# A two-layer video kernel: layer 1's norm in one GpSimd pass, idle matmuls and half band rows in the first phase, new engine orders

### What does this kernel compute?

```python
# x: 4 videos x 8 frames x 56 x 56 positions x C = 96 channels, float32
# layer 0
x = x + L0_conv(_ln_c(x))        # w_f, w_ft; two depthwise convs in space (3x3, 5x5), two in time (3, 5),
                                 # gelu and gates, means; q * mod * mod_t; projection w_proj
t = t + L0_ffn(_ln_t(t))         # 96 -> 384 -> 96, relu; fp8 products, fp16 results
# layer 1
x = x + L1_conv(_ln_c(x))        # depthwise 5x5: gate = conv * alpha + bias; gate * xn + xn
t = t + L1_ffn(_ln_t(t))

def _ln_c(v, eps=1e-6):
    m = mean(v, axis=-1); s = var(v, axis=-1)
    return (v - m) / sqrt(s + eps)
```

### What does the change do?

Four things are altered. (1) Band matrices 0 and 1 are stored once for half of the positions, 392 elements wide instead of 336, and phase B loads each as two DMAs of 56 partitions from shifted columns. (2) In the first `rows1` TensorE runs `warm`: matmuls 512 columns wide into a bank that nobody reads, 12 in turn 3 and 2 in each later turn. (3) Layer 1's norm becomes one GpSimd pass, x * rstd; mean * rstd is formed per row in a small tile and subtracted where phase G copies a channel. (4) The first `rows1`, the last `rows1` and all `rows2` get new orders for PE, ACT, DVE, POOL and SP. The tile `st_sd` is gone (`st_rstd` is used in place), and six one-column constants share a tile.

```diff
-    band_s = [nc.dram_tensor(f"band_s{i}", (C, POS, KC), F32).ap() for i in range(3)]
+    band_s = [nc.dram_tensor(f"band_s{i}", (C, W, KC + W), F32).ap() for i in range(2)]
+    band_s += [nc.dram_tensor("band_s2", (C, POS, KC), F32).ap()]
...
+            def band_half_part(i, q, side):
+                lo, mid = GROUP * q, W // 2
+                edges = [(w, 1, EDGES[w]) for w in EDGES if w // mid == side]
+                for w, count, strip in edges + [(max(2, mid * side), mid - 2, INNER)]:
+                    src = bass.AP(tensor=strip_s.tensor, offset=((3 * lo + i) * STRIPS + strip) * STRIP + W - 1 - w,
+                                  ap=[[3 * STRIPS * STRIP, GROUP], [-1, count], [1, KC + W]])
+                    sp.dma_start(band_s[i][lo:lo + GROUP, w:w + count, :], src).then_inc(s_band[q], 16)
...
+            def load_s(dst, i, k, done):
+                for r in range(2):
+                    at = W * (1 - r)
+                    sp.dma_start(dst[W * r:W * (r + 1)], band_s[i][k, :, at:at + KC]).then_inc(done, 16)
...
-                        sp.dma_start(b_w0[:, j, :], band_s[0][k + 4]).then_inc(b_w0_in[j], 16)
+                        load_s(b_w0[:, j, :], 0, k + 4, b_w0_in[j])
...
+            def warm(count):
+                for _ in range(count):
+                    nc.tensor.matmul(ps[:, F_TR, 0:4 * TP], tmean[:], ident[:].unsqueeze(1).to_broadcast([TP, 4, TP]), start=True, stop=True)
...
+                def turn_first(k, f, a):          # TensorE, first rows1
+                    if 3 <= k < R:
+                        warm(12 if k == 3 else 2)
+                    a(t_ctx, k - 2, 0)
+                    a(tr_a, k - 1, 1)
+                    a(t_ctx, k - 2, 1)
+                    a(q, k - 1, 0)
+                    a(s_ctx, k - 1, 0)
+                    a(q, k - 1, 1)
+                    a(s_ctx, k - 1, 1)
+                    a(tr_a, k, 0)
...
+                def turn_last(k, f, a):           # VectorE, last rows1
+                    f(res, k, 0)
+                    f(bn_f, k + 5)
+                    f(res, k, 1)
+                    f(relu, k + 2, 1)
+                    f(rstd_f, k + 5)
+                    f(yb, k + 1, 0)
+                    f(h8, k + 2, 1)
+                    f(relu, k + 3, 0)
+                    f(yb, k + 1, 1)
...
-            def centre_d(n):
-                r = n % R
+            def scale_d(n):
+                r, i = n % R, nD.slot + n % 2
+                after(pool, nD.rstd, n + 1)
+                nc.gpsimd.tensor_tensor(d_mr[:, :, r], moment(i, 1), st_rstd[:, i, :], ALU.mult).then_inc(nD.centred, 1)
                 after(pool, c_trt, 2 * (n - r + min(R - 1, (T * C * (r + 1) - 1) // (TT * CG))) + 2)
                 if T * C * (r + 1) > spare:
                     after(pool, c_qm_done, 2 * (n - r) + 2 * R)
-                norm_centre(pool, nD, n, x_row(n), xn1[:, :, r, :])
-
-            def scale_d(n):
                 after(pool, nD.centred, n + 1)
-                norm_scale(pool, nD, n, xn1[:, :, n % R, :], xn1[:, :, n % R, :])
+                norm_scale(pool, nD, n, x_row(n), xn1[:, :, r, :])
...
-                    c(centre_d, k - 3)
+                    c(scale_d, k - 6)
+                    f(scale_f, k)
                     f(centre_f, k + 1)
-                    c(scale_d, k - 3)
-                    f(scale_f, k + 1)
...
-                        nc.gpsimd.tensor_copy(g_x[:, (j + 3) % DEEP], xn1[:, :, :, bass.ds(k + 3, 1)].rearrange("p t k o -> p t (k o)")).then_inc(g_x_in, 1)
+                        nc.gpsimd.tensor_tensor(g_x[:, (j + 3) % DEEP], xn1[:, :, :, bass.ds(k + 3, 1)].rearrange("p t k o -> p t (k o)"), d_mr[:], ALU.subtract).then_inc(g_x_in, 1)
```

More of the change, by code:

```diff
@@ L115, in metaformer @@
     tmean = place("tmean", [TP, TP], F32)
[L116 to L119, removed]
+    cols = place("cols", [POS, 6], F32)
+    ones, alpha, gate_bias, gate_bias1, eps_c, eps_t = (cols[:, i:i + 1] for i in range(6))
     w1q = [place(f"w1q{i}", [C, HID], FP8) for i in range(2)]
@@ L124, in metaformer @@
     stats = place("stats", [POS, 4, T // 2, 6], F32)
-    st_sd = place("st_sd", [POS, 4, T], F32)
-    eps_c = place("eps_c", [POS, 1], F32)
-    eps_t = place("eps_t", [POS, 1], F32)
     st_rstd = place("st_rstd", [POS, 4, T], F32)
@@ L189, in metaformer @@
     c_wh = place("c_wh", [CG + 1, T, C], F32)
+    d_mr = place("d_mr", [POS, T, ROW_PAIRS], F32)
     end.append(cursor[0])
@@ L311, in norm_sd @@
             after(act, s.stats, n + 1)
-            nc.scalar.activation(st_sd[:, i, :], moment(i, 2), ACT.Sqrt, bias=eps[:], scale=1.0 / C).then_inc(s.sd, 1)
+            nc.scalar.activation(st_rstd[:, i, :], moment(i, 2), ACT.Sqrt, bias=eps[:], scale=1.0 / C).then_inc(s.sd, 1)
         def norm_rstd(dve, s, n):
@@ L316, in norm_rstd @@
             after(dve, s.sd, n + 1)
-            nc.vector.reciprocal(st_rstd[:, i, :], st_sd[:, i, :]).then_inc(s.rstd, 1)
+            nc.vector.reciprocal(st_rstd[:, i, :], st_rstd[:, i, :]).then_inc(s.rstd, 1)
         def norm_centre(pool, s, n, src, dst):
@@ L409, in band_s_part @@
                     sp.dma_start(band_s[i][lo:lo + n, W * r + w:W * r + w + count, :], src).then_inc(done, 16)
+            def band_half_part(i, q, side):
[5 more added lines that the diff above has]
+                    sp.dma_start(band_s[i][lo:lo + GROUP, w:w + count, :], src).then_inc(s_band[q], 16)
             def band_part(part):
-                q, i, r = part // 4, part // 2 % 2, part % 2
+                q, i, side = part // 4, part // 2 % 2, part % 2
                 band_t_part(q, part % 4)
-                band_s_part(i, s_band[q], GROUP * q, GROUP, r)
+                band_half_part(i, q, side)
+            def load_s(dst, i, k, done):
+                for r in range(2):
+                    at = W * (1 - r)
+                    sp.dma_start(dst[W * r:W * (r + 1)], band_s[i][k, :, at:at + KC]).then_inc(done, 16)
             def load_x(n):
@@ L444, in turn @@
                     a(store_q, k - 2)
-                    if v == 0 and 0 <= k + 2 < 24:
+                def turn_first(k, f, a):
+                    a(load_x, k + 1)
+                    a(store_q, k - 2)
+                    if 0 <= k + 2 < 24:
                         band_part(k + 2)
-                turns1(v, 8, 8, turn)
+                def turn_last(k, f, a):
+                    f(store_out, k)
+                turns1(v, 8, 8, turn_first if v == 0 else turn_last if v == VIDEOS else turn)
             def video(v, first):
@@ L453, in video @@
                     for q in range(C // GROUP):
-                        sp.wait_ge(s_band[q], 16 * 24)
+                        sp.wait_ge(s_band[q], 16 * 16)
                 def phase_b(k, j, live):
@@ L465, in phase_b @@
                         sp.dma_start(b_wt[:, j], band_t[k + 4]).then_inc(b_wt_in[j], 16)
-                        sp.dma_start(b_w1[:, j, :], band_s[1][k + 4]).then_inc(b_w1_in[j], 16)
+                        load_s(b_w1[:, j, :], 1, k + 4, b_w1_in[j])
                 channels(sp, C, 4, phase_b)
@@ L642, in turn, with turn_first, turn_last @@
                     f(tr_f, k + 3, 0)
-                turns1(v, 8, 8, turn)
+                def turn_first(k, f, a):
+                    if 3 <= k < R:
[8 more added lines that the diff above has]
+                    a(tr_a, k, 0)
+                def turn_last(k, f, a):
+                    f(y, k - 2, 0)
+                    f(hid, k, 0)
+                    f(tr_f, k + 1, 0)
+                    f(y, k - 2, 1)
+                    f(hid, k, 1)
+                    f(tr_f, k + 1, 1)
+                turns1(v, 8, 8, turn_first if v == 0 else turn_last if v == VIDEOS else turn)
             def rows2(v):
                 def turn(k, f, c):
[L648 to L663, removed]
+                    f(hid, k - 5, 0)
+                    c(tr_s, k - 2, 1)
+                    f(tr_f, k - 5, 1)
+                    c(proj, k - 3, 0)
+                    c(tr_t, k - 2, 0)
+                    c(proj, k - 3, 1)
+                    f(y, k - 6, 0)
+                    c(tr_t, k - 2, 1)
+                    c(mod_s, k - 2, 0)
+                    f(hid, k - 5, 1)
+                    c(mod_t, k - 2, 0)
+                    f(tr_f, k - 4, 0)
+                    c(tr_s, k - 1, 0)
+                    f(y, k - 6, 1)
+                    c(mod_s, k - 2, 1)
+                    c(mod_t, k - 2, 1)
                 turns2(v, 8, 8, turn)
@@ L687, in phase_b @@
                                          start=True, stop=True).then_inc(b_t1, 1)
-                        pe.wait_ge(b_w0_in[b], START + 4 * C * v + 4 * (k + 3 - b) + 16)
+                        pe.wait_ge(b_w0_in[b], START + 8 * C * v + 8 * (k + 3 - b) + 32)
                         pe.wait_ge(b_sx_in, START + n + 4)
@@ L696, in phase_b @@
                         nc.tensor.matmul(ps[:, 2, 0:NT], b_wt[:, b, TPITCH:TROW], g1t[:, u, :], start=True, stop=True).then_inc(b_t2, 1)
```

(72 more changed lines are left out.)

### Where does the old version spend its time?

The page is one execution under the profiler, slowest core; times in us unless marked ns, Lnnn a source line. Parts: engine busy times, 40 slices in busy tenths (PEclk is TensorE's granted clock), DMA queues, the critical chain, the costliest instruction groups (busy, mean ns, idle before and its releaser), DMA issues.

```text
span 4301.8 us, 102789 instructions
## 1 busy us (share of the span) xinstructions
PE 3944.6 (92%) x28288; PEld 3453.6 (80%) x28288; DVE 3270.6 (76%) x8872; ACT 3109.8 (72%) x6238; POOL 2159.3 (50%) x2354
## 2 busy tenths in 40 slices
PE   5999999979899999998899999998899999998976
PEld 4789997769678998777777998876777999776944
DVE  2335667987996666997897665998899566798798
ACT  1337776874897776884798776886599777687477
POOL 1114554664663554665554554565565455465543
PEclk9859999989999999998899999998999999998955
DMA  7854445414444443223344443222444444221412
GB/s 213 245 152 138 138 132 157 119 48 129 109 123 129 140 138 85 72 62 100 103 117 122 139 140 107 76 71 67 114 120 117 141 139 128 74 71 47 125 39 52
DMA packets 594261, 487.97 MB, mean 113 GB/s; under 512 B 349001, under 2 KB 572362, under 8 KB 593866
## 3 DMA queue, kind: packets, MB, share of 16 engines
q1 hardware_dynamic: 593962, 484.17, 40.7%
HBM read 404.21 MB, written 137.31 MB: 126 GB/s over the span
## 4 chain that ended last, share of the span: by engine, by line
PE 56%; DVE 29%; issue 6%; ACT 3%; DMA 3%; SPq 1%; POOL 1%; DVEq 0%; ACTq 0%; POOLq 0%
PE ps L675 30%; DVE f_h L974 8%; DVE stats L303 6%; PE ps L565 3%; DVE spat L988 3%; PE ps L686 3%; PE ps L696 3%; PE ps L707 3%; PE ps L550 3%; PE ps L557 3%; DVE f_y L984 3%; DVE c_prod L1008 2%; DVE c_prod L1013 2%; DMA out_dram<-spat 2%; PE ps L533 2%
## 5 line engine op out<-in xcount | busy, mean ns | idle before, releaser
L675 PE MATMUL ps<-b_sx,b_w 112*112 112x216 f32 (+1 forms) x4608 | 931.2, 352 | 34.5 <-DMA b_w<-band_s 34.2
L675 PEld LDWEIGHTS ps<-b_sx,b_w 112*112 112x112 f32 x4608 | 820.6, 179 | 73.1 <-issue 36.1
L760 ACT ACTIVATE f_h<-ps 128x1344 f16<-128x1344 f32 x448 | 577.9, 1290 | 103.6 <-PE ps L525 95.9
L325 POOL TENSOR_TENSOR f_x<-f_xn,st_rstd 112x768 fp8e5<-112x768 f32 x224 | 338.4, 1511 | 393.5 <-issue 233.3
L974 DVE TENSOR_SCALAR f_h<-f_h,b1q 128x448 f16<-128x448 f16 x1344 | 527.9, 446 | 3.3 <-ACT f_h L760 3.2
L1198 POOL TENSOR_TENSOR p2t<-g2t,second 128x196 f32<-128x196 f32 x384 | 230.4, 600 | 577.0 <-ACT g2t L881 576.4
L675 PE MATMUL ps<-g1s,b_w 112*112 112x216 f32 (+1 forms) x2304 | 488.7, 348 | 0.0
L321 POOL TENSOR_TENSOR f_xn<-spat,stats 112x768 f32<-112x768 f32 x224 | 416.6, 1860 | 123.8 <-DVE stats L303 120.9
L1075 DVE TENSOR_REDUCE second<-ps 112x224 f32 (+1 forms) x384 | 150.3, 391 | 430.4 <-ACT ps L883 430.4
L765 ACT ACTIVATE f_h<-f_h 128x1344 fp8e5<-128x1344 f16 x336 | 443.1, 1320 | 19.6 <-DVE f_h L974 19.6
L533 PEld LDWEIGHTS ps<-w2q,f_h 128*112 128x112 fp8e5 x5376 | 365.0, 145 | 88.1 <-issue 47.6
(11 more groups left out here) (109 smaller groups left out, 9715.6 us busy)
## 6 DMA issues: line engine op xcount, KB each, us to landing
b_w<-band_s SPq DMA_DIRECT2D x1152, 147.0 KB, 2.2
b_wt<-band_t SPq DMA_DIRECT2D x384, 144.0 KB, 2.2
band_s<-strip_s SPq DMA_DIRECT2D x36, 1092.0 KB, 7.7
a_x<-in_x_dram SPq DMA_DIRECT2D x112, 336.0 KB, 3.2
q_scratch<-second SPq DMA_DIRECT2D x112, 336.0 KB, 3.3
second<-q_scratch SPq DMA_DIRECT2D x112, 336.0 KB, 3.1
c_x<-in_x_dram SPq DMA_DIRECT2D x224, 168.0 KB, 2.3
out_dram<-spat SPq DMA_DIRECT2D x112, 336.0 KB, 3.2
```

Source lines behind the costliest of these rows:

```text
L325: nc.gpsimd.tensor_tensor(dst, src, wide(st_rstd[:, s.slot + n % 2, :]), ALU.mult, **cast).then_inc(s.normed, 1)
L675: mm = nc.tensor.matmul(o[:, :, lo:hi], w[:, POS * (1 - off):POS * (2 - off)], rhs(lo + off, hi + off), start=(i == 0), stop=(i == 2))
L760: nc.scalar.activation(f_h16[:, h], ps[:, 0:HB, 0:HALF], ACT.Copy).then_inc(sF[l].h16, 1)
```

### How long did it take before?

| | before |
|---|---|
| median of 3 runs (lowest, highest) | 4333.4 us (4333.36, 4344.89) |
| profiled execution: its time, its span | 4303.6 us, 4301.8 us |
| busy share PE / DVE / ACT / POOL | 92% / 76% / 72% / 50% |
| chain that ended last, by engine | PE 56%, DVE 29%, issue 6%, ACT 3%, DMA 3% |
| `band_s<-strip_s` DMA issues of a whole inner strip | x36, 1092.0 KB each, 7.7 us to landing |
| `a_x<-in_x_dram`, `q_scratch<-second` | x112 each, 336.0 KB |
| GpSimd: FFN centre pass `f_xn` (L321); layer 1 scale pass `second` (L325) | 1860 ns x224 (f_xn), 1653 ns x112 (scale, second) |

### What was expected?

The prediction took TensorE at the lower clock, then DMA, to bound the first phase, and VectorE rows2 and the last rows1. Savings of 46, 22, 6 and 4 us made 78 us, so 4255 us; range 4210 to 4300 us.

### Faster or slower?

The edit saved 3.8% of the run time.

The changed kernel takes 4165.4 us (median of 4 runs, 4160.61 to 4183.41) against 4337.05 us (4333.36 to 4344.89) before, a ratio of 0.9616 with a 95% interval of 0.9586 to 0.9645. That is 172 us faster, and outside the forecast range. The profiled execution took 4160.6 us (span 4159.0 us), 143 us less than the profiled one of before.

The account below looks back on a forecast made before the run.

Parts of the forecast that it names:

- Rows2: All four rows2: 0.2 us less per row pair, 22 us in 112, plus 6 us in the drains.
- except where GpSimd slows VectorE: In rows2, the exception to the centre pass being off the path: estimated at 0.2 us per row pair, 22 us in 112.
- The 1.5 us forecast for each drain: At the end of each rows2: 1.5 us saved in each of four drains, 6 us together.
- Last rows1: The last rows1, bound by VectorE at 186 of 198 us: the same operations in another order give perhaps 4 us.
- First phase: First rows1: a higher TensorE clock and half band rows save 56 us, less about 10 us for twelve wide matmuls: about 46.
- The price of a row pair on TensorE: First rows1 at the raised clock: about 5.8 us per row pair, plus roughly 1.7 us for two wide matmuls.
- at the lower clock throughout: First rows1 before the change: TensorE runs at the lower clock all the time, 210 or 208 ns a record against 121 later.
- DMA would then be the bound: First rows1 after the clock rises: DMA limits a row pair, at some 7.2 us, in practice 7.7 us.
- Phase G's added subtraction stays hidden: Phase G: the subtraction added there costs no time.
- The rival of a clock that stays low under the wide matmuls: First rows1: wide matmuls cost 3.4 us in each of 25 row pairs and 20 us once, kernel near 4405 us; slower 0.06.

### Why was the prediction wrong?

The forecast was a gain of 78 us, in a range of 33 to 123; the measured gain is 172 us. The direction was right, and the size failed in rows2 above all, where the forecast put what GpSimd costs VectorE at 0.2 us per row pair and the runs showed 0.87.

The main cause of the gain is that VectorE no longer waits for GpSimd. In rows2 of the kernel before, three relu instructions of VectorE took 1.87 us where they take 0.82 elsewhere, once in each row pair, because GpSimd's FFN centre pass had begun 0.26 us ahead of them. With that wait gone a row pair takes 9.01 us instead of 9.88 in steady state, and the four rows2 together 78 us less. The proof is the kernel before with a single wait added, which lets this pass begin only behind the relu and takes no work away: the relu took 0.82 us, the row pair 9.05 us, the four rows2 64.5 us less, and the kernel ran at 0.9825 (0.9791 to 0.9859) of its time. The 78 us of rows2 and 20.5 us in the last rows1, which the durations there put down to the same kind of wait, are 98 of the 143 us between the two profiled executions. The first phase gave 59.7 us more, by its higher clock above all, and the middle rows1 took 12.5 us back.

The Trainium skill, "SBUF — State Buffer", section "Who interferes with whom", says that a VectorE instruction in a mode with two ports, or with two inputs from SBUF, shares a pair of ports with GpSimd, that whoever issues first gets the pair for the whole instruction, and that issue order decides who blocks. The traces agree: with the GpSimd pass first the relu took 1.87 us and a residual add, which has two inputs from SBUF, 1.87 us instead of 0.55; with VectorE first the pass took 2.39 us instead of 1.47.

Point by point:

- **Rows2, forecast 28 us, measured 78.** This is the step that failed. The prediction called layer 1's centre pass off the path "except where GpSimd slows VectorE" and put that at an estimated 0.2 us per row pair, from no row. It was 0.87 us in steady state, some 70 us over the four rows2 ahead of their drains. (In three other traces with the same rows2 code the four took up to 1171.5 us, so the gain there is 67 to 78 us.) The removed pass, layer 1's centre pass, did not hold the relu itself; it kept the FFN's centre pass waiting on GpSimd until that fell on the relu. With the pass removed and the old orders kept, a row pair took 9.10 us. With the pass put back under the new orders it took 9.41 us, because another pass then fell on a bias add, 1.04 us instead of 0.30. The 1.5 us forecast for each drain was about right: from the last row pair's first product to the end took 37.5 to 37.7 us before and 35.2 to 36.5 us after, 7.6 us less over the four.
- **Last rows1, forecast 4 us, measured 20.5.** "The same operations in another order" was taken as nearly the same time, since VectorE was busy 186 of 198 us. Much of that busy time was waiting inside instructions: residual adds of 1.87 us beside others of 0.55, a relu group of 3.34 us beside one of 0.82. The trace of the kernel before shows such an add right behind a GpSimd scale pass (`f_x`), one that is not held, and the relu group:

```profile
4174.27 1.87 DVE L988 TENSOR_TENSOR spat<-spat,f_y 112x384 f32<-112x384 f32 x1
...
4178.34 0.55 DVE L988 TENSOR_TENSOR spat<-spat,f_y 112x384 f32<-112x384 f32 x1
...
4180.64 3.34 DVE L974 TENSOR_SCALAR f_h<-f_h,b1q 128x448 f16<-128x448 f16 x3
...
4174.25 1.47 POOL L325 TENSOR_TENSOR f_x<-f_xn,st_rstd 112x768 fp8e5<-112x768 f32 x1 [5.63 <-PE ps L518]
```

With the old orders put back in the last rows1 alone, that phase took 219.5 us again, against 198.8.

- **First phase, forecast 46 us, measured 59.7.** That TensorE was the bound at the lower clock and that wide matmuls raise it was right: without them every row pair took 10.37 us at granted clock 0.50, and the phase 339.7 us instead of 273.7. The price of a row pair on TensorE, 5.8 us and 1.7 for two wide matmuls, was right too: it takes 7.57 us with them and 5.86 in the last row pair, which has none. The prediction read 10.0 us for a row pair of the kernel before; it was 10.35. That TensorE ran there "at the lower clock throughout" was wrong: the granted clock was 1.00 from 181.0 to 191.3 us and again from 314.1 us, and the last row pairs took 6.03 us. That DMA would then be the bound, at 7.7 us per row pair (a value from no row), was wrong as well, though narrowly: row pairs with and without band stores take the same 7.57 us and TensorE is busy all of the time, with DMA at 0.95 between 108 and 162 us. DMA was the bound only when band rows were stored whole (301.8 us). The sum also left out the start, where the `s_ctx` matmuls of the first row pair began at 51.7 us instead of 59.8. With whole band rows they began at 55.3 us, so about half of this is the lighter DMA; the other half was not traced to its cause. Part of the 59.7 us depends on the execution: in the run of the kernel before with one wait added in rows2, whose first phase is the same code, the clock rose at 294.7 us and the phase took 326.1 us, not 333.4.
- **Phase G's added subtraction stays hidden: right**, 453.5 and 453.3 us for the four. The rival of a clock that stays low under the wide matmuls did not come about.

The three terms make 158 us, and the middle rows1, whose orders were not changed, were 12.5 us slower in this pair of traces; that leaves the 143 us by which the profiled executions differ. The medians differ by 172 us, since the profiled execution of the kernel before was some 30 us quicker than its median. The last 30 us are not placed.

The middle rows1 took between 256 and 271 us each in all of these kernels, and the traces show what goes with it: of the 56 residual adds (`spat<-spat,f_y`) in each, 2 to 7 took more than 1.2 us instead of 0.55 where the phase took up to 261.4 us, and 8 to 14 where it took over 267. Each of these slow adds began while a GpSimd pass ran. In the three phases together the adds took 119.7 us before and 129.8 after, 10 of the 12.5 us. What sets how often an add meets a pass there was not tried.

### What carries over to other kernels?

Where VectorE and GpSimd work side by side, look for a VectorE instruction that takes twice its usual time or more in one fixed place, and for the GpSimd pass that began just ahead of it; one wait that lets VectorE go first can give what removing the pass gives. A busy share near 100% does not say that an engine's work is the bound, since waits inside instructions count as busy. Before trusting the clock column, divide a line's busy time by its records in two phases.

### What did the runs show of the hardware?

- Not every VectorE instruction is held. In the kernel before, products that read a bank of PSUM took 0.61 us beside a GpSimd pass as elsewhere:

```profile
1786.03 0.61 DVE L1008 TENSOR_TENSOR c_prod<-ps,second 96x448 f32<-96x448 f32 x1
...
1785.59 1.48 POOL L321 TENSOR_TENSOR second<-spat,stats 112x768 f32<-112x768 f32 x1
```

- A GpSimd pass that comes second can wait for more than one VectorE instruction: in the changed kernel's rows2 a pass took 2.39 us instead of 1.47, 0.92 us more, while the residual add that already ran had only 0.32 us left; it and the three relu instructions right behind it took their usual 0.55 and 0.83 us.
- TensorE can be busy without a gap and stay at 1.2 GHz: without the wide matmuls it was busy 152 of 152 us at granted clock 0.50. With twelve and then two wide matmuls a row pair it ran at 2.4 GHz (clock 1.00) from 67.9 us to the end of the phase. The clock rose 0.65 us after the first of the twelve began; fewer than twelve were not tried. The clock can also rise without them, as it did in the kernel before at 181.0 and 314.1 us. Two wide ones cost 1.7 us a row pair: 7.57 us with them, 5.86 us in the last row pair of the same phase, which has none.
- In the kernel before the clock column reads 1.00 for 110 to 160 us although the records ran at the lower rate; the first clock record of that trace stands at 181.0 us, so the column has nothing to show ahead of that time.
